# First half row of a scan moved from tile (0, 0) to tile (0, 1), and a new order behind the last tile

## The chip, the cores and the metric

One Trainium2 chip, all 8 cores. Each core runs the same program on its own sequence; no core talks to another. The metric is the device time of the slowest core in microseconds, median of the runs.

## What is computed

Input `x` has shape (8, 512, 256). Core c takes sequence c. All arithmetic is float32. In outline:

```python
xn = layernorm(x)
x  = x + L0_attn(xn) + L0_ffn(xn)
xn = layernorm(x)
x  = x + L1_attn(xn) + L1_ffn(xn)

def L0_attn(xn):                      # state space layer, 512 inner rows, 16 states
    xb, z = split(norm(xn) @ in_w + in_b)
    xa = silu(conv4(xb))
    B, C = split(xa @ bc_w + bc_b)                        # 16 rows each
    dt = clip(softplus((xa @ dtr_w + dtr_b) @ dt_w + dt_b), 0.001, 0.1)
    for n in 16 states:               # a scan over the 512 steps for each
        h_n = scan(exp(-(n+1) * dt), mean(dt) * B_n * xa)
    return (sum_n h_n * C_n) * silu(z) @ out_w + out_b

def L0_ffn(x):                        # two layers of local attention and a gated FFN
    for l in 0, 1:
        q, k, v = split(shift(x) @ wqkv[l]);  q, k = rotary(l2norm(q)), rotary(l2norm(k))
        x = x + local_attention(q, k, v, window 128) @ wo[l]
        x = x + gated_gelu_ffn(layernorm(shift(x)))
```

`L1_attn` and `L1_ffn` form the second stage of the kernel, which the change doesn't touch.

## The kernel before

**Two stages.** Stage one (0 to 284 us) runs L0_attn and L0_ffn together, stage two the rest. Each engine has its own program, written out by hand in one order; semaphores carry what one engine needs of another. An engine waits at the head of its queue, so the place of an instruction in the text decides what stands behind it.

**Attention tiles.** Stage one runs over eight tiles, (l, t) with l = 0, 1 for the layer and t = 0 to 3 for 128 rows. In tile g, TensorE does scores, q projection of the next tile, transposes of the first two pairs of heads (`turn_p`), v projection, transposes of the other two pairs, k projection, attention, `turn_qk` of the next tile and the output product `attend_out` ("wo"). VectorE takes the row maxima of the scores (L1216), inverts the row sums, rotates q and k of the next tile (`rotate`: three instructions each; GpSimd's `scale_qk` ends them), scales the attention output (`normalize_out`) and adds the output product to the rows (`add_rows`). ScalarE does the exponentials, the squares of q and k, and most copies out of PSUM. The FFN of tile g - 2 runs inside tile g.

**The scan in half rows.** The 16 states times 4 chunks of 128 inner rows are cut into 32 half rows (`HALVES`), numbered j: state n = j // 2, chunks 0, 1 or 2, 3. A half row takes: GpSimd `inputs(j)` (L1388, B row times xa, 128 x 1024), ScalarE `write_decays(j)` (two exponentials into PSUM), VectorE `scans` (two instructions, L1140) and `weigh_states` (one, L1064, times the C row in PSUM that TensorE makes in `ssm_row`), GpSimd `sums(j)` (L1403). `POINTS` names, for each j, the place in the order at which it is due: ahead of the change j = 0 at part D of tile (0, 0), then four in each of the seven other tiles (parts A to D), then three behind the last tile ("tail"). `scans(point)`, `weigh_states(point)`, `decays(point)`, `ssm_row(point)` and `rows(point)` do something only if the point is in the list. `half_row` is scans and weighing together.

**Tile (0, 0)** also makes the step sizes dt: TensorE the dt product (`ssm_rates`), VectorE `rate_inputs` (L1109, four instructions), ScalarE `rates`, VectorE `clip_rates`, TensorE their mean, VectorE `split_rows`: first the B rows times the mean (SyncE stores them and loads them back as rows for all partitions, `load_row`), then five instructions which split the C rows into three bfloat16 parts for `ssm_row`.

**Behind the last tile** VectorE does the half rows j = 29 to 31, the FFN of tiles (1, 2) and (1, 3) (`hidden`; `norm_starts` and `norm_ends`, L1079, for the layer norm), `last_gates` (the silu gates times the last C row, ahead of need) and `stage_two_rates` (two small instructions for stage two). GpSimd's `gates` are L1421, its `sums` L1403. TensorE does the FFN and then the scan's output product (`ssm_out`).

Of the kernel before, what the change touches and what calls it, by code (L numbers as in the profile page):

```python
# [220 lines left out]

POINTS = [(0, 0, "D")] + [tile + (part,) for tile in ATT[1:] for part in "ABCD"] + [("tail", i) for i in range(3)]
HALF_AT = {point: j for j, point in enumerate(POINTS)}
HALVES = 2 * NS
SLOTS = 4
# [45 lines left out]
def stage_one(nc, ctx, block, ps, mem, w, consts):  # L271
# [271 lines left out]
    def _(pe):  # L543
# [198 lines left out]
        for g, (l, t) in enumerate(ATT):  # L742
# [6 lines left out]
            if ahead:  # L749
                project(*ahead, "q")  # L750
            turn_p(l, t, range(2))
            ssm_row((l, t, "A"))
            if ahead:
# [41 lines left out]
    def _(act):  # L795
# [90 lines left out]
        def decays(point):  # L886

            j = HALF_AT.get(point)
            if j is None:
                return  # L890
            if j == 0:
                write_decays(0)
            if j + 1 < HALVES:
                write_decays(j + 1)
# [19 lines left out]
        def attention(l, t):  # L914
            g = l * NT + t
# [21 lines left out]
            for p in range(PAIRS):  # L937
                exps(p)
            if ahead:
                square(*ahead, 0)  # L940
# [27 lines left out]
            if g:  # L968
                ffn_features(*ATT[g - 1])
            decays((l, t, "D"))  # L970

# [87 lines left out]
    def _(dve):  # L1059
# [57 lines left out]

        def split_rows():
            FB.emptied(dve, ("BCR",))
            tt(bcr[:, 0, :], bcr[:, 0, :], MB.filled(dve, ("mean",))[0:NS, :], ALU.mult)\  # L1120
                .then_inc(MB.emptied_sem["dve"], 1)
            rows, part = bcr[:, 1, :], rounded[:, 0, :]
            chain(nc.vector.tensor_copy(bc3[0:NS, 0, :], rows))
            chain(tt(left, rows, bc3[0:NS, 0, :], ALU.subtract))
            chain(nc.vector.tensor_copy(part, left))
            nc.vector.tensor_copy(bc3[32:32 + NS, 0, :], part)
            tt(bc3[64:64 + NS, 0, :], left, part, ALU.subtract).then_inc(c_split, 1)
# [82 lines left out]
        def attention(l, t):  # L1210
            g = l * NT + t
            lo = 0 if t else P
            ahead = ATT[g + 1] if g + 1 < TILES else None
            for p in range(PAIRS):
                bank = split3(FB.filled(dve, ("s", l, t, p)), 2)
                nc.vector.tensor_reduce(nmax[:, p, :], bank[:, :, lo:], AX, ALU.max, negate=True)\  # L1216
                    .then_inc(smax_ready, 1)
            scans((l, t, "A"))
            if g == 0:
                rate_inputs()  # L1220
            FB.emptied(dve, ("s", l, t, PAIRS - 1))
# [16 lines left out]
            if g == 0:  # L1238
                split_rows()
            if g:  # L1240
                norm_ends(*ATT[g - 1])
            weigh_states((l, t, "B"))
            normalize_out(l, t)
            weigh_states((l, t, "C"))
            if behind(g):
# [89 lines left out]
        weigh_states(("tail", 0))  # L1335
        last_gates()
        for b in range(HIDDEN_BANKS):
            hidden(1, 2, b)
        norm_starts(1, 3)
        stage_two_rates()  # L1340
        norm_ends(1, 3)
        half_row(("tail", 1))
        add_rows(("down", 1, 2), 2)
        scans(("tail", 2))
# [7 lines left out]
    def _(pool):  # L1352
# [52 lines left out]
        def rows(point):  # L1405
            j = HALF_AT.get(point)
            if j is None:
                return
            if j == 0:
                for i in range(SLOTS):  # L1410
                    inputs(i)
            sums(j)
            if j + SLOTS < HALVES:
                inputs(j + SLOTS)
# [17 lines left out]
        scale_qk(0, 0)  # L1432
        for g, (l, t) in enumerate(ATT):
            if g + 1 < TILES:
                scale_qk(*ATT[g + 1])
            for part in "ABCD":
                rows((l, t, part))
# [784 lines left out]
```

## Time and profile before

| | |
|---|---|
| median of 3 runs | 461.83 us (460.32 to 463.55) |
| profiled execution | 462.05 us |
| its span, from first to last instruction, slowest core (3) | 460.3 us |
| spans of the 8 cores | 452.7 to 460.3 us |
| mean granted TensorE clock of the cores | 0.970 to 0.981 |
| busy: TensorE, VectorE, ScalarE, GpSimd | 89%, 66%, 56%, 53% |
| chain that ended last | TensorE 70%, VectorE 13%, ScalarE 8%, DMA 3% |

All times below are of core 3. In a timeline row the columns are start, duration, engine, line, operation, output and inputs, number; in brackets is the idle time of the engine before it and what ended it. PE is TensorE, DVE VectorE, ACT ScalarE, POOL GpSimd, SP SyncE. Rows of the chain have start, duration and the work. The granted clock is a share of full speed.

### The profile page before, as it was taken

The page shows a single profiled execution, that of the slowest core. Times are in us where ns is not written, and L with a number is a line of the kernel's source. Part 1 is how long each engine was busy: PE and PEld are TensorE (multiplying, and loading weights), DVE is VectorE, ACT ScalarE, POOL GpSimd, SP SyncE. Part 2 cuts the span into 40 slices and gives each one's busy share as a digit, 9 for nine tenths or more (in the row PEclk, how much of TensorE's full clock was granted, in tenths as well). Part 3 has the DMA queues.
Part 4 walks back from the last instruction along what each step waited for, and adds up shares of the span by engine and source line. Part 5 has one row for each costly group of instructions (what it writes and reads, how often), then busy time and mean ns, then how long its engine had stood idle before and what let it go on. Part 6 is the DMA issues. An engine that isn't in the chain of part 4 may idle for free.

```text
span 460.3 us, 6553 instructions; the slowest of 8 cores (452.7 to 460.3 us)
## 1 busy us (share of the span) xinstructions
PE 410.3 (89%) x2334; PEld 274.3 (60%) x2334; DVE 302.6 (66%) x509; ACT 259.9 (56%) x592; POOL 243.6 (53%) x140
## 2 busy tenths in 40 slices
PE   0699978689999889999986879998999999999997
PEld 0344435457768576767765767445455445877785
DVE  4392578989899999989958896720678105533321
ACT  1368755758687777868656766333387442343122
POOL 0194038497798999699788964226312004312420
PEclk9999898989999999999997979999999999999999
DMA  6878712001013101004148253000000000000000
GB/s 144 217 204 190 211 57 61 27 22 37 9 38 140 36 23 36 25 30 65 8 123 280 75 187 93 1 0 1 0 1 1 0 0 1 0 1 13 13 1 23
DMA packets 29350, 27.53 MB, mean 60 GB/s; under 512 B 14359, under 2 KB 24166, under 8 KB 29318
## 3 DMA queue, kind: packets, MB, share of 16 engines
q1 hardware_dynamic: 29318, 27.11, 21.8%
q8 instruction: 19, 0.31, 0.3%
q14 instruction: 13, 0.11, 0.1%
HBM read 25.50 MB, written 0.56 MB: 57 GB/s over the span
## 4 chain that ended last, share of the span: by engine, by line
PE 70%; DVE 13%; ACT 8%; issue 3%; DMA 3%; POOL 2%; SPq 1%; DVEq 0%; ACTq 0%; POOLq 0%
PE ps L1691 35%; PE ps L545 30%; DVE one_st L1140 3%; PE ps L554 2%; DMA one_xs<-one_xf 2%; PE ps L664 1%; DMA one_xs<-in_L_attn_x 1%; DVE one_scratch L1064 1%; DVE one_ssq L1203 1%; DVE one_qk L1064 1%; ACT L181 1%; PE ps L1699 1%; DVE one_hid L1299 1%; ACT one_dt L798 1%; DVE one_xs L1079 1%
## 5 line engine op out<-in xcount | busy, mean ns | idle before, releaser
L1388 POOL TENSOR_TENSOR one_st<-one_brow,one_xa 128x1024 f32<-128x1024 f32 x32 | 75.2, 2355 | 11.4 <-DMA one_brow<-rows_b 7.5
L1140 DVE TENSOR_TENSOR_SCAN one_st<-ps,one_st 128x512 f32<-128x512 f32 x64 | 74.5, 1206 | 1.8 <-POOL one_st L1388 1.8
L1403 POOL TENSOR_TENSOR one_y<-one_y,one_st 128x1024 f32<-128x1024 f32 x29 | 68.5, 2362 | 3.8 <-DVE one_st L1064 3.8
L545 PEld LDWEIGHTS ps<-one_hid,one_w 128*128 128x128 f32 (+1 forms) x384 | 46.0, 189 | 4.7 <-issue 2.2
L545 PE MATMUL ps<-one_hid,one_w 128*128 128x128 f32 (+1 forms) x384 | 47.9, 286 | 0.9 <-ACT one_hid L798 0.9
L545 PE MATMUL ps<-one_wqkv,one_hT 128*128 128x512 f32 x96 | 46.5, 610 | 2.4 <-ACT one_sm L798 2.4
L798 ACT ACTIVATE ps<-one_dt 128x512 f32<-128x512 f32 x64 | 36.4, 602 | 6.9 <-DVE one_st L1140 6.9
L1373 POOL TENSOR_TENSOR one_qk<-one_qk,one_scratch 128x1024 f32<-128x1024 f32 x8 | 18.9, 2360 | 34.0 <-DVE one_scratch L1064 34.0
L181 ACT ACT_TABLE_LOAD x26 | 33.4, 1283 | 5.8 <-PE ps L1691 3.9
L798 ACT ACTIVATE one_sm<-ps,one_nmax 128x256 f32<-128x256 f32 (+1 forms) x64 | 27.7, 457 | 14.0 <-DVE one_nmax L1216 14.0
L1064 DVE TENSOR_TENSOR one_st<-one_st,ps 128x1024 f32<-128x1024 f32 x29 | 35.1, 1211 | 0.2
L2134 POOL TENSOR_TENSOR two_vt<-two_v,two_decay_k 128x1024 f32<-128x1024 f32 x3 | 6.6, 2206 | 47.1 <-PE ps L1691 29.8
L2134 POOL TENSOR_TENSOR two_ogg<-two_og,two_gate 128x512 f32<-128x512 f32 x8 | 10.1, 1273 | 39.5 <-DVE two_og L1978 39.5
L1216 DVE TENSOR_REDUCE one_nmax<-ps 128x2 f32<-128x512 f32 (+1 forms) x32 | 18.4, 619 | 15.3 <-PE ps L545 15.1
L545 PEld LDWEIGHTS ps<-one_wqkv,one_hT 128*128 128x128 f32 x96 | 17.5, 195 | 17.4 <-issue 13.5
L545 PE MATMUL ps<-one_w,one_hid 128*128 128x256 f32 (+2 forms) x96 | 25.0, 403 | 2.0 <-DVE one_hid L1299 2.0
L545 PEld LDWEIGHTS ps<-one_w,one_hid 128*128 128x128 f32 (+2 forms) x96 | 17.4, 195 | 8.0 <-issue 3.7
L664 PEld LDWEIGHTS ps<-one_ident,one_sm 128*128 128x128 f32 x112 | 12.5, 141 | 15.1 <-DVE one_scratch L1064 9.5
L1378 POOL TENSOR_TENSOR one_qk<-one_qk,one_rnorm 128x1024 f32<-128x1024 f32 x8 | 15.3, 1909 | 10.5 <-ACT one_rnorm L798 10.2
L545 PE MATMUL ps<-one_wo,one_oT 128*128 128x256 f32 x64 | 18.3, 438 | 2.1 <-ACT one_kT L798 1.7
L545 PE MATMUL ps<-one_hid,one_vv 128*64 128x128 f32 x224 | 15.7, 297 | 4.9 <-DVE one_hid L1299 4.9
L664 PE MATMUL ps<-one_ident,one_sm 128*128 128x128 f32 x112 | 15.7, 277 | 4.6 <-DVE one_scratch L1064 3.7
(220 smaller groups left out, 873.7 us busy)
## 6 DMA issues: line engine op xcount, KB each, us to landing
one_brow<-rows_b SPq DMA_DIRECT2D x16, 256.0 KB, 3.6
one_wqkv<-in_L_ffn_wqkv SPq DMA_DIRECT2D x2, 1536.0 KB, 9.7
one_w<-in_L_ffn_w SPq DMA_DIRECT2D x2, 1364.0 KB
one_w<-in_L_ffn_w SPq DMA_DIRECT2D x2, 640.0 KB
one_in_w<-in_L_attn_in_w SPq DMA_DIRECT2D x1, 1024.0 KB, 7.9
one_wo<-in_L_ffn_wo SPq DMA_DIRECT2D x2, 512.0 KB, 9.6
two_wq<-in_L_attn_Wq SPq DMA_DIRECT2D x1, 1024.0 KB, 7.0
two_w1t<-in_W_turned SPq DMA_DIRECT2D x1, 1024.0 KB, 15.7
```

The source lines that it names most:

```text
L181: self.nc.scalar.preload_act_table_set(self.now)
L545: return pe.matmul(out, lhsT, rhs, start=first, stop=last)
L664: last = pe.transpose(bank[:, h, k, :], sm[:, p, h, k * P:(k + 1) * P], ident)
L798: return nc.scalar.activation(out, src, func, **kw)
L1064: return nc.vector.tensor_tensor(out, a, b, op)
L1140: nc.vector.tensor_tensor_scan(s, decay[:, i % 2, :], s, 0.0, ALU.mult, ALU.add).then_inc(scanned, 1)
L1216: nc.vector.tensor_reduce(nmax[:, p, :], bank[:, :, lo:], AX, ALU.max, negate=True)\
L1373: nc.gpsimd.tensor_tensor(qk[:], qk[:], sq[:], ALU.add).then_inc(rotated, 1)
L1388: nc.gpsimd.tensor_tensor(st[:, slot:slot + 2, :], row, xa[:, 2 * half:2 * half + 2, :], ALU.mult)\
L1403: nc.gpsimd.tensor_tensor(rows, rows, st[:, slot:slot + 2, :], ALU.add).then_inc(y_added, 1)
L1691: return pe.matmul(out, lhsT, rhs, start=first, stop=last)
L2134: return nc.gpsimd.tensor_tensor(out, a, b, op)
```

## The change

Five edits:

- The point of half row j = 0 is (0, 1, "first") instead of (0, 0, "D"). On VectorE it is done whole (two scans and the weighing) behind the row maxima of tile (0, 1), ahead of that tile's scans A. TensorE makes its C row after the first two pairs of transposes. ScalarE's decays for j = 0 stay at the end of tile (0, 0); those for j = 1 come behind the exponentials of tile (0, 1). GpSimd's first four `inputs` stay where they were in time; its wait for the weighing and the fifth input come at the head of tile (0, 1).
- `rate_inputs` stands ahead of the row maxima of tile (0, 0).
- `split_rows` is cut in two. The B rows (`mean_rows`) stay; the split of the C rows comes behind `normalize_out`.
- Behind the last tile `last_gates` moves from ahead of the hidden products to between `norm_starts` and `norm_ends`.
- `stage_two_rates` moves from ahead of `norm_ends` to behind the half row of ("tail", 1).

```diff
-POINTS = [(0, 0, "D")] + [tile + (part,) for tile in ATT[1:] for part in "ABCD"] + [("tail", i) for i in range(3)]
+POINTS = [(0, 1, "first")] + [tile + (part,) for tile in ATT[1:] for part in "ABCD"] + [("tail", i) for i in range(3)]
...
             turn_p(l, t, range(2))
+            ssm_row((l, t, "first"))
             ssm_row((l, t, "A"))
...
-            if j == 0:
-                write_decays(0)
             if j + 1 < HALVES:
                 write_decays(j + 1)
...
             for p in range(PAIRS):
                 exps(p)
+            decays((l, t, "first"))
...
             if g:
                 ffn_features(*ATT[g - 1])
+            else:
+                write_decays(0)
             decays((l, t, "D"))
...
-        def split_rows():
+        def mean_rows():
             FB.emptied(dve, ("BCR",))
             tt(bcr[:, 0, :], bcr[:, 0, :], MB.filled(dve, ("mean",))[0:NS, :], ALU.mult)\
                 .then_inc(MB.emptied_sem["dve"], 1)
+
+        def split_rows():
             rows, part = bcr[:, 1, :], rounded[:, 0, :]
...
+            if g == 0:
+                rate_inputs()
             for p in range(PAIRS):
                 bank = split3(FB.filled(dve, ("s", l, t, p)), 2)
                 nc.vector.tensor_reduce(nmax[:, p, :], bank[:, :, lo:], AX, ALU.max, negate=True)\
                     .then_inc(smax_ready, 1)
+            half_row((l, t, "first"))
             scans((l, t, "A"))
-            if g == 0:
-                rate_inputs()
...
             if g == 0:
-                split_rows()
+                mean_rows()
             if g:
                 norm_ends(*ATT[g - 1])
             weigh_states((l, t, "B"))
             normalize_out(l, t)
+            if g == 0:
+                split_rows()
             weigh_states((l, t, "C"))
...
         weigh_states(("tail", 0))
-        last_gates()
         for b in range(HIDDEN_BANKS):
             hidden(1, 2, b)
         norm_starts(1, 3)
-        stage_two_rates()
+        last_gates()
         norm_ends(1, 3)
         half_row(("tail", 1))
+        stage_two_rates()
         add_rows(("down", 1, 2), 2)
...
-            if j == 0:
-                for i in range(SLOTS):
-                    inputs(i)
             sums(j)
...
         for g, (l, t) in enumerate(ATT):
+            rows((l, t, "first"))
             if g + 1 < TILES:
                 scale_qk(*ATT[g + 1])
+            if g == 0:
+                for i in range(SLOTS):
+                    inputs(i)
             for part in "ABCD":
                 rows((l, t, part))
```

## Rows read from the trace of the kernel before

**Rows 1.** The page, busy time, share of span and instructions of each engine

```profile
PE 410.3 (89%) x2334; PEld 274.3 (60%) x2334; DVE 302.6 (66%) x509; ACT 259.9 (56%) x592; POOL 243.6 (53%) x140
```

**Rows 2.** The chain that ended last in order of time: start, us, what

```profile
70.96 7.04 PE ps L545 x45
...
79.27 2.13 DVE one_st L1140 x2
```

**Rows 3.** Timeline, all engines, first part of tile (0, 0): rates and rotation

```profile
45.01 3.67 PE L545 MATMUL ps<-one_bcr,one_dt_w 16*128 16x512 f32 x8
...
52.22 2.72 DVE L1109 TENSOR_SCALAR one_dt<-ps,one_col 128x512 f32<-128x512 f32 x4
...
54.66 0.60 ACT L798 ACTIVATE one_scratch<-ps 128x512 f32<-128x512 f32 x1 [1.15 <-PE ps L545]
...
55.35 0.69 DVE L1064 TENSOR_TENSOR one_qk<-ps,one_rope 128x512 f32<-128x512 f32 x1 [0.30 <-PE ps L664]
```

**Rows 4.** Timeline, all engines, end of tile (0, 0)

```profile
66.17 1.96 POOL L1378 TENSOR_TENSOR one_qk<-one_qk,one_rnorm 128x1024 f32<-128x1024 f32 x1
66.40 2.27 DVE L1064 TENSOR_TENSOR one_hid<-one_bcr,one_bc 16x512 f32<-16x512 f32 x1
...
68.19 1.09 PE L554 MATMUL ps<-one_ident,one_qk 128*128 128x128 f32 x8 [2.06 <-POOL one_qk L1378]
...
70.17 0.69 DVE L1064 TENSOR_TENSOR one_oT<-ps,one_oT 128x512 f32<-128x512 f32 x1
...
70.96 3.62 PE L545 MATMUL ps<-one_wo,one_oT 128*128 128x256 f32 x8 [1.68 <-ACT one_kT L798]
72.69 2.34 DVE L1140 TENSOR_TENSOR_SCAN one_st<-ps,one_st 128x512 f32<-128x512 f32 x2 [1.83 <-POOL one_st L1388]
...
75.26 1.22 DVE L1064 TENSOR_TENSOR one_y<-one_st,ps 128x1024 f32<-128x1024 f32 x1
```

**Rows 5.** Timeline, all engines, tile (0, 1): transposes, k product, rotation of k, turned q

```profile
83.54 1.09 PE L664 MATMUL ps<-one_ident,one_sm 128*128 128x128 f32 x8 [0.50 <-DVE one_scratch L1064]
...
84.47 1.88 PE L545 MATMUL ps<-one_wqkv,one_hT 128*128 128x512 f32 x4
...
87.53 0.67 DVE L1064 TENSOR_TENSOR one_qk<-ps,one_rope 128x512 f32<-128x512 f32 x1
...
93.98 1.24 PE L554 MATMUL ps<-one_ident,one_qk 128*128 128x128 f32 x8 [3.23 <-POOL one_qk L1378]
```

**Rows 6.** Windows: length, busy us of PE, PEld, DVE, ACT, POOL; clock, DMA, GB/s

```profile
70.00:72.00 2.00, 1.04 (x3) 0.89 (x4) 0.83 (x2) 0.97 (x2) 1.69 (x1) 0.73 0.07 27
...
94.00:96.00 2.00, 2.00 (x12) 1.91 (x13) 2.00 (x2) 1.32 (x3) 2.00 (x1) 0.70 0.00 0
```

**Rows 7.** Timeline, all engines, tile (1, 3) and what comes behind it

```profile
245.84 2.36 POOL L1403 TENSOR_TENSOR one_y<-one_y,one_st 128x1024 f32<-128x1024 f32 x1
...
247.58 0.77 DVE L1079 TENSOR_SCALAR one_xs<-one_xs,one_mv,one_rstd 128x256 f32<-128x256 f32 x1
...
262.10 1.22 DVE L1064 TENSOR_TENSOR one_scratch<-one_xb,ps 128x1024 f32<-128x1024 f32 x1 [0.30 <-PE ps L545]
...
263.83 2.37 POOL L1403 TENSOR_TENSOR one_y<-one_y,one_st 128x1024 f32<-128x1024 f32 x1
...
266.22 2.36 DVE L1079 TENSOR_SCALAR one_xs<-one_xs,one_mv,one_rstd 128x256 f32<-128x256 f32 x1
266.27 2.17 POOL L1421 TENSOR_TENSOR one_y<-one_y,one_xb 128x1024 f32<-128x1024 f32 x1
...
270.06 8.41 PE L545 MATMUL ps<-one_hid,one_w 128*128 128x128 f32 x48 [0.90 <-ACT one_hid L798]
...
277.06 2.60 DVE L1064 TENSOR_TENSOR one_y<-one_y,one_st 128x512 f32<-128x512 f32 x2
...
278.39 7.17 PE L545 MATMUL ps<-one_out_w,one_y 128*128 128x256 f32 x32
```

**Rows 8.** The instructions of line 1079: count, ns min/median/max, first and last start

```profile
L1079 DVE TENSOR_SCALAR one_xs<-one_xs,one_mv,one_rstd x12: 389/407/2364, 9.9 to 266.2; 128x256 f32<-128x256 f32 x12
```

## The prediction

> **What bounds the kernel now.** I read the page first: TensorE is busy 89% of the span [rows 1], so only time in which TensorE waits, or runs at the lower of its two clock levels, can be won. Second, the chain of waits in order of time: between 70 and 90 us, and again near 266 us, it leaves TensorE. At 70.96 us it enters a stretch that begins with the output product of tile (0, 0), and at 79.27 us it goes over to VectorE's scans [rows 2]. Third, the timeline of these places [rows 3, 4, 5, 7] and the granted clock [rows 6]. The second stage, from 284 us on, is not touched. The reader should look, in each row, at the end of one instruction and the start of what it lets go.
>
> **Part 1, step sizes (rate_inputs) ahead of the row maxima in tile (0, 0).** Four VectorE instructions, 2.72 us, move from behind the maxima to ahead of them. Their source, the dt product, is finished at 45.01 + 3.67 = 48.7 us, so the last ends near 49.4 us, when VectorE is idle and the first maximum is not yet due. What do they free? The reciprocal, then the rotation at 55.35 us. But that rotation needs ScalarE's square of 54.66 to 55.26 us, which waits for TensorE [rows 3]. Worth 0.0 us; bounds 0 and 0.1 (the gap from square to rotation).
>
> **Part 2, split_rows behind normalize_out.** Before, mean_rows and the five instructions that split the C rows stand ahead of normalize_out, which therefore runs from 70.17 to 70.86 us, and the output product starts at 70.96 us. TensorE was done with the turned q and k at 68.19 + 1.09 = 69.28 us. The profile names ScalarE's copy of kT as the releaser; but the product doesn't read kT, and 70.96 us follows VectorE's end by 0.10 us, so I take VectorE [rows 4]. After the change normalize_out can run at about 66.2 us, so the product starts at 69.3 us: 1.66 us earlier. The five split instructions now lie behind it. The subtraction took 2.27 us because it ran beside GpSimd's multiplication of 66.17 to 68.13 us, and ended 0.54 us after that [rows 4]; moved behind 66.9 us they meet the same GpSimd instruction, and end near 70.5 us, hidden behind the product. Nothing waits for the split any more: the C row is asked for in tile (0, 1).
>
> The product itself took 3.62 us [rows 4], while four matmuls with as many columns in all took 1.88 us at 84.47 us [rows 5]. The difference, 1.74 us, is the clock: between 70 and 72 us 0.73 of full was granted, that is, a switch from 2.4 to 1.2 GHz [rows 6]. TensorE had done only 1.09 us of work between idle stretches of 2.06 and 1.68 us [rows 4]. The second of these is what this part removes. I take it that the clock then stays up, bounds 0 and 1.74 us gained; all eight cores show 3.35 to 3.75 us for this product, one pattern. So the output product would end at 71.2 us instead of 74.6 us, 3.4 us earlier; the scores and row maxima of tile (0, 1) follow it.
>
> **Part 3, the first half row moves to tile (0, 1).** Two scans (2.34 us with their overlap, 2.25 us from start to the next start) and one weighing (1.22 us, step 1.13 us) leave the end of tile (0, 0) [rows 4]. There they cost next to nothing: VectorE waited for GpSimd and TensorE anyway. They now stand behind the row maxima of tile (0, 1), ahead of the next scans, which are on the chain at 79.27 us [rows 2]. The cover is gone, and the cost is 2.25 + 1.13 = 3.4 us on the path maxima, scans, rotation of q, transposes of the last pairs, rotation of k, GpSimd's scaling, turned q and k. Queued behind: on VectorE the reciprocal and both rotations; on ScalarE write_decays(1) stands ahead of the square of q and waits for the second scan, which costs about 1.5 us of ScalarE's lead but ends before the square is needed; on TensorE the C row of 0.4 us runs while it would wait. GpSimd's four inputs (b times xa) keep their time, as they wait for a DMA; the fifth and scaling for the next tile wait for the weighing, long before the scaling is due. SyncE's row loads come behind earlier shift DMAs: sooner, if anything.
>
> Sum for parts 2 and 3: -3.4 + 3.4 = 0.0 us, or +1.7 us if the clock falls as before.
>
> One new stall remains. The transposes at 83.54 us started after TensorE had stood idle for 0.50 us, when rotated q had freed a bank [rows 5]. With 3.4 us more of VectorE work in between, and its own work 3.4 us earlier, it sits idle some 3.6 us (0.5 + 3.4, less the C row's 0.4 us that now falls into it). An idle stretch of 3.23 us ahead of 93.98 us [rows 5] ended with the clock at 0.70 and below [rows 6]. If that comes here too, the k product runs at about 3.3 us instead of 1.88 us, and with ScalarE's square it is ready up to 1.2 us after VectorE would reach it (in the old order VectorE reached it at 87.53 us, the product having ended at 86.35 us [rows 5]). I take +0.8 us; bounds 0 and 1.3.
>
> **Part 4, the tail.** The old order is last_gates, hidden products, statistics of tile (1, 3), the second stage's rates, norm_ends. norm_ends took 2.36 us from 266.22 us, beside GpSimd's gate multiplication of 266.27 to 268.44 us [rows 7]; the same instruction has a median of 0.41 us over 12 [rows 8]. New order: hidden products, statistics, last_gates, norm_ends, half_row, rates. last_gates (1.22 us) leaves the front, so statistics end near 264.2 us, ScalarE's root takes its 0.5 us under last_gates, and norm_ends is issued near 265.4 us. Now GpSimd is in its sum of 263.83 to 266.20 us. norm_ends waits for its end, but it is first in line ahead of the gates; it ends near 266.5 us instead of 268.58 us: 2.1 us gained. The hidden products of tile (1, 3), at 270.06 us, follow it at a fixed distance, the output product at 278.39 us follows them [rows 7], and VectorE's half row too, so 2.1 us reach the end. Bounds: 0 (GpSimd's gates win again) and 4.4 (below).
>
> The rows show norm_ends lasting until just behind GpSimd's instruction, twice: 0.14 us behind it at 268.58 us, and 0.15 us behind it at 248.35 us [rows 7]. The Trainium skill, SBUF — State Buffer, section "SBUF: two separate sides", states that some VectorE instructions and GpSimd's share a port as a lock, and that whichever starts first keeps it to its end. The trace agrees with the lock, with these numbers; its recorded starts (266.22 and 266.27 us) would give the port to VectorE, which did not get it.
>
> The rates now speak against the change: they are issued as GpSimd starts the half row's sum, and may wait for all of it, as a sum lasts 2.37 us [rows 7]. VectorE's last additions, which ended at 279.66 us, would be 2.1 us earlier without such a wait and 0.3 us later with it, at about 280.0 us. Half of the 32 output matmuls (3.6 of 7.17 us) waits for them: 283.6 us against 285.56 us [rows 7]. So the gain would be 1.9 rather than 2.1 us: a small matter here.
>
> **Sum.** 0.0 (parts 1 to 3) + 0.8 (k product) - 2.1 (tail) = -1.3 us. The profiled execution was 462.05 us (span 460.3 us and 1.75 us around it), which gives 460.75 us. The median of the three runs is 0.22 us lower than that execution, so I say 460.5 us.
>
> **The rivals.**
> 1. The clock falls at the output product of tile (0, 0) as before. For it: 2.06 us idle and 1.09 us of work ahead are unchanged. Against it: the product follows at once. Then +1.7 + 1.2 - 2.1 = +0.8 us, 462.7 us: slower than before. It decides once the product takes over some 3 us; the half row's 3.4 us are then not paid back. Chance 0.22.
> 2. GpSimd's gates win the port from norm_ends again. For it: at 266.22 us VectorE was 0.05 us ahead and lost. Against it: it now waits from 265.4 us on, and the norm_ends of 247.58 us, issued while GpSimd was busy, ran as soon as that instruction ended, ahead of GpSimd's next [rows 7]. By the rule of the Trainium skill named above the same two outcomes are possible, and the first to start decides. Tail 0.0: 462.7 us. Chance 0.13.
> 3. The clock stays up everywhere. In the tail the 48 hidden matmuls took 8.41 us [rows 7], and 6144 columns at 1.88 us per 2048 [rows 5] would be 5.6 us. Then VectorE's additions bound: 279.66 - 2.1 + 3.6 = 281.2 us against 285.56 us, -4.4 us, and with nothing lost at the k product 457.7 us. For it: the first idle stretch in the tail shrinks as last_gates leaves. Against it: the waits for norm_ends and for ScalarE behind it remain. Chance 0.15.
> 4. The change does not do what it says in tile (0, 0): the product was held by something else than normalize_out, as the releaser that the profile names suggests, and starts at 70.96 us as before. Against it: the 0.10 us between VectorE's end and its start. Then nothing pays for the half row: +3.4 + 1.2 - 2.1 = +2.5 us, 464.6 us. Chance 0.05.
>
> My forecast has 0.45. Executions of the kernel before differ by 3.2 us, so about 1% (4.6 us) is what a measurement can tell from no change. The range of 457.3 to 464.2 us takes in rivals 1 to 3 and leaves some 2 in 10 for that spread. Faster by over 1% (below 457.2 us) needs rival 3 and a good run: 0.10. Slower by over 1% (above 466.4 us) needs rivals 1 and 2 and more: 0.03. Within 1%: 0.87.
>
> **What would show it.** In tile (0, 0): rate inputs before 49.5 us and no other change of the rotation; output product right behind the turned k; its duration near 1.9 us (right) or 3.5 us (rival 1). In tile (0, 1): maxima some 3.4 us earlier, then four scans and a weighing, TensorE idle about 3.6 us ahead of the transposes, and GpSimd's addition near 90 us as before. In the tail: norm_ends ending within 0.4 us of GpSimd's sum, and the hidden products 2.1 us earlier in relation to the last half row's scans. The forecast is wrong if GpSimd's addition in tile (0, 1) comes 2 us or more later, or if norm_ends still lasts 2.4 us.

## The result, and the profile after

In 20 runs of each the kernel before took 461.46 us (median) and the changed one 460.56 us. The ratio is 0.9956, 95% interval 0.9938 to 0.9973: some 2 us less (1.2 to 2.9), and within 1% of no change. The forecast was 460.5 us.

Some executions find cores of this chip at a granted clock of 0.92 or less where the others have 0.97: the ratios leave these executions out (7 of the 20 of the changed kernel, whose other 13 have a median of 459.72 us), and so do the core values below, which are of cores with a mean clock of some 0.96 or more, called undisturbed.

A page shows one core. To see where time went on all eight I cut each core at five marks: the first turned q of tile (0, 0) on TensorE; GpSimd's addition of k's halves in tile (0, 1) (L1373 before, L1380 after); TensorE's output products of tiles (1, 2) and (1, 3); and the first transposes of stage two. Between them lie segments A, B, C, D.

| us | opening | A | B | C | D | stage two | span |
|---|---|---|---|---|---|---|---|
| core 3 before | 68.19 | 21.41 | 136.13 | 28.56 | 32.11 | 173.87 | 460.3 |
| core 3 after | 69.06 | 22.45 | 135.78 | 27.32 | 30.20 | 173.86 | 458.7 |
| difference | +0.87 | +1.04 | -0.34 | -1.24 | -1.91 | -0.01 | -1.6 |
| median of 8 before | 66.03 | 21.61 | 136.14 | 27.36 | 31.91 | 173.86 | |
| median of 8 after | 65.47 | 22.45 | 135.79 | 25.68 | 29.08 | 173.86 | |

The change touches A and D and, through the clock, B. D has two levels before, some 32 us on five cores and 30.3 us on three, so its median makes the gain look large: in the mean of the eight cores D falls by 2.1 us (31.4 to 29.3). A and B together are 158.3 us before and 158.0 us after in the mean, 157.8 and 158.2 us in the median: what A loses B gives back in large part. Opening and C vary with transfers: C holds VectorE's wait for a DMA in tile (1, 3), 4.59 us on core 3 before and 3.22 us after.

The page after, busy line and the chain's shares:

```profile
PE 410.5 (90%) x2334; PEld 273.2 (60%) x2334; DVE 302.2 (66%) x509; ACT 259.6 (57%) x592; POOL 243.8 (53%) x140
...
PE 71%; DVE 13%; ACT 5%; DMA 4%; issue 3%; POOL 2%; SPq 1%; DVEq 0%; ACTq 0%; POOLq 0%
```

No engine's work changed [rows 1]. Only places differ. Tile (0, 0) after, core 3, timeline by engine (rates and reciprocal on VectorE, the square on ScalarE; then the end of the tile on VectorE and TensorE):

```profile
46.12 1.54 DVE L1111 TENSOR_SCALAR one_dt<-ps,one_col 128x512 f32<-128x512 f32 x2 [8.71 <-PE ps L545]
...
49.59 0.75 DVE L1111 TENSOR_SCALAR one_dt<-ps,one_col 128x512 f32<-128x512 f32 x1 [0.95 <-PE ps L545]
...
55.59 0.60 ACT L799 ACTIVATE one_scratch<-ps 128x512 f32<-128x512 f32 x1 [0.65 <-PE ps L545]
...
67.10 0.69 DVE L1066 TENSOR_TENSOR one_oT<-ps,one_oT 128x512 f32<-128x512 f32 x1 [0.88 <-PE ps L545]
67.71 1.57 DVE L1127 CAST one_bc<-one_bcr 16x512 bf16<-16x512 f32 x1
...
69.06 1.09 PE L554 MATMUL ps<-one_ident,one_qk 128*128 128x128 f32 x8 [2.00 <-POOL one_qk L1385]
69.99 1.89 PE L545 MATMUL ps<-one_wo,one_oT 128*128 128x256 f32 x8
```

normalize_out is done at 67.79 us, and the output product follows the turned q and k with no idle time, at 1.89 us instead of 3.62 us [rows 4]. Seven of the eight cores show 1.89 us. Then tile (0, 1):

```profile
73.44 1.29 DVE L1222 TENSOR_REDUCE one_nmax<-ps 128x2 f32<-128x512 f32 x2 [1.03 <-PE ps L545]
...
76.28 2.33 DVE L1144 TENSOR_TENSOR_SCAN one_st<-ps,one_st 128x512 f32<-128x512 f32 x2
78.70 1.22 DVE L1066 TENSOR_TENSOR one_y<-one_st,ps 128x1024 f32<-128x1024 f32 x1
...
84.20 1.21 PE L664 MATMUL ps<-one_ident,one_sm 128*128 128x128 f32 x8 [3.89 <-DVE one_scratch L1066]
85.20 3.50 PE L545 MATMUL ps<-one_wqkv,one_hT 128*128 128x512 f32 x4
...
89.42 0.69 DVE L1066 TENSOR_TENSOR one_qk<-ps,one_rope 128x512 f32<-128x512 f32 x1 [1.15 <-PE ps L545]
...
98.09 2.19 PE L545 MATMUL ps<-one_wo,one_oT 128*128 128x256 f32 x8
```

The half row stands between maxima and scans A; TensorE idles 3.89 us (0.50 before), and its k product runs at the lower clock: 0.51 of full between 85 and 87 us. In tile (0, 0) the clock is up instead, 1.00 between 70 and 72 us (0.73 before [rows 6]):

```profile
70.00:72.00 2.00, 2.00 (x12) 1.52 (x10) 1.39 (x4) 1.85 (x4) 0.92 (x1) 1.00 0.43 158
...
85.00:87.00 2.00, 2.00 (x6) 0.97 (x5) 1.93 (x5) 0.89 (x3) 0.00 (x0) 0.51 0.00 0
```

The tail after, core 3:

```profile
264.03 0.43 DVE L1072 BATCH_NORM_STATS2 one_stat<-one_xs 128x6 f32<-128x256 f32 x1 [0.35 <-DMA one_xs<-one_xf]
264.82 1.22 DVE L1066 TENSOR_TENSOR one_scratch<-one_xb,ps 128x1024 f32<-128x1024 f32 x1
265.96 2.38 DVE L1081 TENSOR_SCALAR one_xs<-one_xs,one_mv,one_rstd 128x256 f32<-128x256 f32 x1
...
271.83 0.17 DVE L1268 TENSOR_SCALAR two_rate<-two_rate 128x24 f32<-128x24 f32 x1
...
263.57 2.37 POOL L1410 TENSOR_TENSOR one_y<-one_y,one_st 128x1024 f32<-128x1024 f32 x1
266.02 2.17 POOL L1425 TENSOR_TENSOR one_y<-one_y,one_xb 128x1024 f32<-128x1024 f32 x1
271.99 2.36 POOL L1410 TENSOR_TENSOR one_y<-one_y,one_st 128x1024 f32<-128x1024 f32 x1 [3.80 <-DVE one_st L1066]
...
268.39 0.44 PE L554 MATMUL ps<-one_ident,one_xs 128*128 128x128 f32 x2 [2.57 <-DVE one_xs L1081]
269.73 7.17 PE L545 MATMUL ps<-one_hid,one_w 128*128 128x128 f32 x48 [0.90 <-ACT one_hid L799]
```

On this core norm_ends is issued 0.02 us behind the end of GpSimd's sum (265.94 us) and still waits for all of the gates, as in [rows 7]. On the other seven cores it starts before the sum ends and is over within 0.3 us of that end. So the page shows the one core on which norm_ends lost its turn.

### The profile page after: what moved, and what is told of

Read it like the earlier page. It is cut to its first block, busy times and chain, and to the rows that moved or that the text cites. A ratio compares the mean times of both kernels' runs of the same rounds, so it can differ in the third digit from the quotient of the medians.

```text
span 458.7 us, 6553 instructions; the slowest of 8 cores (450.8 to 458.7 us)
## 1 busy us (share of the span) xinstructions
PE 410.5 (90%) x2334; PEld 273.2 (60%) x2334; DVE 302.2 (66%) x509; ACT 259.6 (57%) x592; POOL 243.8 (53%) x140
## 4 chain that ended last, share of the span: by engine, by line
PE 71%; DVE 13%; ACT 5%; DMA 4%; issue 3%; POOL 2%; SPq 1%; DVEq 0%; ACTq 0%; POOLq 0%
PE ps L1699 35%; PE ps L545 30%; DVE one_st L1144 4%; DMA one_xs<-one_xf 3%; PE ps L554 3%; PE ps L664 1%; DVE one_scratch L1066 1%; DMA one_xs<-in_L_attn_x 1%; DVE one_qk L1066 1%; DVE one_ssq L1207 1%; PE ps L1707 1%; ACT one_dt L799 1%; DVE one_xs L1081 1%; DVE one_nmax L1222 1%; ACT one_sm L799 1%
## 5 line engine op out<-in xcount | busy, mean ns | idle before, releaser
L545 PE MATMUL ps<-one_wqkv,one_hT 128*128 128x512 f32 x96 | 47.7, 624 | 2.3 <-ACT one_sm L799 2.3
L545 PEld LDWEIGHTS ps<-one_hid,one_w 128*128 128x128 f32 (+1 forms) x384 | 44.7, 185 | 4.6 <-issue 2.2
L545 PE MATMUL ps<-one_hid,one_w 128*128 128x128 f32 (+1 forms) x384 | 46.6, 281 | 0.9 <-ACT one_hid L799 0.9
L1380 POOL TENSOR_TENSOR one_qk<-one_qk,one_scratch 128x1024 f32<-128x1024 f32 x8 | 18.9, 2358 | 36.5 <-DVE one_scratch L1066 36.5
L545 PEld LDWEIGHTS ps<-one_kT,one_qT 64*128 64x128 f32 x224 | 14.6, 197 | 6.3 <-issue 6.3
```

What stands on the lines that cost most here:

```text
L545: return pe.matmul(out, lhsT, rhs, start=first, stop=last)
L1380: nc.gpsimd.tensor_tensor(qk[:], qk[:], sq[:], ALU.add).then_inc(rotated, 1)
```

## The experiments

Unless said otherwise each is the kernel before with one part of the diff, of which the main lines are shown, and "before" is the kernel before on the same chip in the same hour.

**Parts 1 to 3 alone, and part 4 alone.** The diff's first half, then its second half.

> Only parts 1 to 3 (rate inputs, split_rows, first half row); the tail keeps the old order. Segment A is the time from the first transposes of q in tile (0, 0) to GpSimd's addition of q and k in tile (0, 1): 21.6 us before, 22.45 us after, medians of 8 cores. Segment D is the time from the output product of tile (1, 3) to the first transposes of stage two: 31.9 us before, 29.1 us after. My theory: A 22.4, D 31.9, the whole 0.5 to 0.9 us slower than before. Rival (the head is what won, by shift DMAs that leave earlier, and by a shorter DMA wait in tile (1, 3)): 1 to 2 us faster than before.

> Only part 4 (last_gates behind the statistics, the second stage's rates behind the half row). My theory: segment A 21.6 us as before, segment D 29.1 us as after, the whole 2 to 3 us faster than before, and faster than the full change by 0.8 us. Rival (the head is what won): no faster than before by more than 0.5 us.

Head alone: ratio 1.0003 (0.9977 to 1.0029). Tail alone: 0.9934 (0.9908 to 0.9959). So the gain is the tail's, and of the head neither a gain nor a loss shows. With the head A is 22.43 to 22.46 us on all eight cores and B 134.48 us (median, 136.14 before); D stays at 32.20 us. The head was expected to cost 0.5 to 0.9 us: A's loss came, but B gave it back. With the tail D is 30.18 us (28.57 to 31.23) where 29.1 us was expected, A 21.68 us. The ratio says some 3 us, and D fell by only 1.7 us in the median; where the rest comes from is not shown.

**The split alone.** `split_rows` behind normalize_out; the half row stays in tile (0, 0).

```diff
             if g == 0:
-                split_rows()
+                mean_rows()
...
             normalize_out(l, t)
+            if g == 0:
+                split_rows()
```

> Only the split behind normalize_out; the first half row stays at the end of tile (0, 0). My theory: the output product starts 1.7 us earlier and takes 1.9 us, but the two scans of the half row still wait for GpSimd's first input and stand ahead of the row addition and of the row maxima on VectorE, so segment A stays within 21.1 to 21.6 us: the split gains nothing until the half row leaves. Rival (split and half row add up): segment A 3.4 us shorter, 18.2 us.

The product of tile (0, 0) follows the turned q at once and lasts 1.89 us on six cores, yet the first maxima of tile (0, 1) start 8.7 us behind the turned q (median; 8.5 us before). Core 0, VectorE, GpSimd, and TensorE:

```profile
69.54 2.34 DVE L1142 TENSOR_TENSOR_SCAN one_st<-ps,one_st 128x512 f32<-128x512 f32 x2 [2.25 <-POOL one_st L1392]
...
73.24 2.48 DVE L1218 TENSOR_REDUCE one_nmax<-ps 128x2 f32<-128x512 f32 x4
...
67.09 9.33 POOL L1392 TENSOR_TENSOR one_st<-one_brow,one_xa 128x1024 f32<-128x1024 f32 x4 [2.25 <-DMA one_brow<-rows_b]
...
72.34 0.59 PE L545 MATMUL ps<-one_window,one_ident_bf 128*128 128x512 bf16 x2 [2.88 <-DVE one_xf L1064]
```

VectorE sits in front of the scans of j = 0, which wait for GpSimd's first input, and that for a DMA; the 3.4 us won on TensorE turn into an idle stretch of 2.88 us. A is 21.91 us in the median (21.1 to 21.6 us expected; 21.61 us before): nothing gained. The one execution took 463.91 us.

**The half row alone,** without the split.

```diff
-POINTS = [(0, 0, "D")] + [tile + (part,) for tile in ATT[1:] for part in "ABCD"] + [("tail", i) for i in range(3)]
+POINTS = [(0, 1, "first")] + [tile + (part,) for tile in ATT[1:] for part in "ABCD"] + [("tail", i) for i in range(3)]
...
+            half_row((l, t, "first"))
             scans((l, t, "A"))
```

> Only the first half row in tile (0, 1); the split stays ahead of normalize_out. My theory: the output product of tile (0, 0) starts 1.7 us behind the transposes and takes 3.6 us as before, and the half row's 3.4 us plus about 1 us for the k product at the lower clock come on top: segment A about 25 to 26 us. Rival (the half row was already on the path at the end of tile (0, 0)): segment A below 23 us.

On the six undisturbed cores A is 27.25 to 28.19 us, 5.6 to 6.6 us over before and beyond the 25 to 26 us that I expected, and the output product of tile (0, 0) still stands behind its gap and lasts 3.75 us. From the first maxima to GpSimd's addition it is 18.8 to 19.0 us instead of 13.2 us: the half row's 3.4 us and the stall that it makes are paid, and nothing pays them back. So parts 2 and 3 are worth something only together: the split makes TensorE early, and moving the half row lets VectorE follow.

**Part 1 alone.** `rate_inputs` ahead of the maxima.

> The kernel before with part 1 alone: rate_inputs ahead of the row maxima of tile (0, 0). Each core is cut at marks on TensorE and GpSimd; segment A runs from the first turned q of tile (0, 0) to GpSimd's addition of tile (0, 1), and was 21.6 us in the kernel before (median of the 8 cores). My theory (it moves VectorE's work into idle time and frees nothing, because the rotation of q waits for ScalarE's square): the last of the four rate instructions starts near 49.5 us, the rotation of q still starts about 0.1 us behind the end of the square, output product of tile (0, 0) behind a gap of about 1.7 us and 3.6 us long, A 21.6 us within 0.4, total equal to before within 0.3%. Rival (step sizes sooner let ScalarE's rates and the mean run sooner, and with them everything to normalize_out): normalize_out of tile (0, 0) starts at least 0.3 us sooner behind the turned q, A at most 21.1 us.

A on the undisturbed cores is 21.4 to 22.8 us, the product takes 3.57 to 3.75 us behind its gap: nothing to see of a gain. Three of the six cores lie above the 21.2 to 22.0 us that I expected (22.7 to 22.8 us), as three of eight do before (22.2 to 22.7 us). The total stays open.

**The tail's two edits apart.** First only `last_gates` is moved.

```diff
-        last_gates()
...
         norm_starts(1, 3)
+        last_gates()
         stage_two_rates()
         norm_ends(1, 3)
```

Then only the rates, with last_gates where it was.

```diff
         norm_starts(1, 3)
-        stage_two_rates()
         norm_ends(1, 3)
         half_row(("tail", 1))
+        stage_two_rates()
```

> The kernel before with one edit of the tail: last_gates between the statistics and the rates of stage two; the rates stay ahead of norm_ends. Segment D runs from the output product of attention tile (1, 3) to the first transposes of stage two: 31.9 us in the kernel before, 29.1 us with all of the change (medians of 8 cores). Theory one (moving last_gates is the whole gain, the rates cost nothing where they stand): norm_ends ends with GpSimd's sum, lasts under 1.6 us on most cores, D 29 to 30 us. Theory two (the rates wait for the end of GpSimd's sum, norm_ends is issued behind the gates' start and waits for those too): a rate instruction lasts over 0.5 us, norm_ends 2.3 us or more on most cores, D 31.3 to 32.2 us.

> The kernel before with the other edit of the tail alone: the rates of stage two behind the half row of (tail, 1); last_gates stays ahead of the hidden products. Segment D (output product of attention tile (1, 3) to the first transposes of stage two) was 31.9 us in the kernel before. Theory one (the order of norm_ends and GpSimd's gates is decided by some tenths of a us, and taking 0.2 us of rates away ahead of norm_ends is enough): norm_ends starts before GpSimd's sum ends and ends within 0.4 us of that end on at least 5 cores, D 29.5 to 30.5 us. Theory two (the statistics come too late by last_gates' 1.2 us, so the norm_ends is issued behind the gates' start anyway): norm_ends still lasts 2.2 us or more on at least 5 cores, D 31.5 to 32.2 us.

Only last_gates: norm_ends lasts 2.27 to 2.37 us on the four undisturbed cores and gets no turn ahead of the gates on any of the eight; D is 30.0 to 32.4 us. Core 3, VectorE and GpSimd:

```profile
259.44 1.62 DVE L1261 TENSOR_SCALAR two_rate<-two_rate 128x24 f32<-128x24 f32 x1
...
261.05 2.37 DVE L1079 TENSOR_SCALAR one_xs<-one_xs,one_mv,one_rstd 128x256 f32<-128x256 f32 x1
...
258.68 2.35 POOL L1403 TENSOR_TENSOR one_y<-one_y,one_st 128x1024 f32<-128x1024 f32 x1
261.10 2.17 POOL L1421 TENSOR_TENSOR one_y<-one_y,one_xb 128x1024 f32<-128x1024 f32 x1
```

Only the rates: on seven cores norm_ends starts before the sum's end and is over within 0.3 us of it, D 29.32 us (median of six). Core 7:

```profile
265.79 0.41 DVE L1079 TENSOR_SCALAR one_xs<-one_xs,one_mv,one_rstd 128x256 f32<-128x256 f32 x1 [0.51 <-ACT one_rstd L798]
...
263.64 2.35 POOL L1403 TENSOR_TENSOR one_y<-one_y,one_st 128x1024 f32<-128x1024 f32 x1
266.07 2.17 POOL L1421 TENSOR_TENSOR one_y<-one_y,one_xb 128x1024 f32<-128x1024 f32 x1
...
269.60 5.73 PE L545 MATMUL ps<-one_hid,one_w 128*128 128x128 f32 x48 [0.90 <-ACT one_hid L798]
```

So the rates held norm_ends. A rate instruction on 24 elements per partition, 0.17 us when alone, lasted 1.62 us, to just behind the end of GpSimd's sum; behind it come two tiny ones, and then norm_ends is 0.02 us late for its turn. Before, six of the eight cores show the same (a rate instruction of 0.68 to 2.08 us); on core 5 the rates waited for the gates too, and core 7 lost the turn by waiting for ScalarE's root. Core 3:

```profile
265.52 0.70 DVE L1261 TENSOR_SCALAR two_rate<-two_rate 128x24 f32<-128x24 f32 x1
266.15 0.15 DVE L1265 TENSOR_SCALAR two_unit<-two_unit 128x2 f32<-128x2 f32 x1
```

The rates take the turn that norm_ends needs. Moving last_gates 1.2 us out of the way does not help, because the rates wait for the same end (on one core for that of the gates). The exception is core 2 of that run: its rates took 0.17 us, and norm_ends, behind last_gates, was still 0.15 us late.

**GpSimd's order instead of VectorE's.**

```diff
-        gates(slice(2, IC), HALVES - 4, rest_gated)
         rows(("tail", 1))
+        gates(slice(2, IC), HALVES - 4, rest_gated)
```

> The kernel before with one edit on GpSimd and none on VectorE: behind the last tile GpSimd's sum of the half row of (tail, 1) stands ahead of its first block of gates instead of behind it. GpSimd then waits for VectorE's half row, which stands behind norm_ends, so it holds nothing while norm_ends runs. Theory one (norm_ends lasted 2.36 us only because GpSimd's multiplication held what both need): norm_ends lasts at most 0.8 us on at least 6 cores, the hidden products of tile (1, 3) come 1.5 to 2 us sooner, segment D (output product of attention tile (1, 3) to the first transposes of stage two) falls from 31.9 us to 29.5 to 30.5 us, and the total by 1.5 to 2.4 us (ratio 0.995 to 0.997), if the gates, now some 2 us later on GpSimd, are still done before VectorE's last additions need them. Theory two (norm_ends is slow for another reason, such as its own operands): it still lasts over 2 us, D 31.9 us or more. Theory three (the later gates become the bound): norm_ends short, hidden products sooner, but the last additions and the output product of the scan start behind GpSimd's last gates, D 31 us or more.

norm_ends lasts 0.40 or 0.41 us and the hidden products of tile (1, 3) 5.73 us on all eight cores, and yet D is 33.16 us (30.70 to 35.79). Core 0:

```profile
261.55 0.40 DVE L1079 TENSOR_SCALAR one_xs<-one_xs,one_mv,one_rstd 128x256 f32<-128x256 f32 x1
...
265.60 2.37 POOL L1403 TENSOR_TENSOR one_y<-one_y,one_st 128x1024 f32<-128x1024 f32 x1 [4.08 <-DVE one_st L1064]
267.92 5.89 POOL L1421 TENSOR_TENSOR one_y<-one_y,one_xb 128x1024 f32<-128x1024 f32 x3
...
272.45 8.83 PE L545 MATMUL ps<-one_out_w,one_y 128*128 128x256 f32 x32 [2.91 <-POOL one_y L1421]
```

The third theory: the stall moves to GpSimd, which idles 4.08 us and then makes the output product wait. The undisturbed cores average 457.4 us (24 of them) against 457.3 us before (34).

**The half row further back; GpSimd's gates cut in two; the changed kernel again.** Built on the changed kernel. ScalarE's decays for the half row move behind its square of q (not shown).

```diff
-            half_row((l, t, "first"))
-            scans((l, t, "A"))
+            if g != 1:
+                scans((l, t, "A"))
...
                 rotate(*ahead, 0)
+            if g == 1:
+                half_row((l, t, "first"))
+                scans((l, t, "A"))
```

The second has, beside this, the cut:

```diff
-        gates(slice(2, IC), HALVES - 4, rest_gated)
+        for c in range(2, IC):
+            gates(slice(c, c + 1), HALVES - 4, rest_gated)
```

> The changed kernel with its moved half row further back: in tile (0, 1) VectorE does reciprocal and rotation of q right behind the row maxima, and only then the half row (two scans, one weighing) and scans A; ScalarE's decays for it stand behind its square of q. In the changed kernel TensorE idled 3.9 us ahead of the transposes of the last pairs and the k product then took 3.5 us at the lower clock. Segment A (first turned q of tile (0, 0) to GpSimd's addition of tile (0, 1)) was 22.45 us there, 21.6 us in the kernel before. My theory (the half row's 3.4 us ahead of the rotation of q made the idle stretch, and this the slow k product): no idle stretch above 1 us ahead of those transposes, k product 1.88 us, A 20.5 to 21.7 us, total 0.8 to 1.5 us under the changed kernel. Rival (the half row behind the rotation of q delays the rotation of k and GpSimd's scaling by the same time, so that only the place of the stall moves): rotation of k waits for nothing, but comes as late as before, A 22.2 us or more, total as the changed kernel's.

> As the run with the half row behind the rotation of q, and GpSimd's gates behind the last tile cut in two instructions of half the width (512 instead of 1024 elements). Where norm_ends misses its turn by some hundredths of a us, it then waits for one short instruction (some 1.1 us) and not for 2.2 us. Theory (GpSimd's instruction holds what both need to its own end, and no longer): norm_ends lasts at most 1.6 us on each core on which it is issued behind the gates' start; segment D (output product of attention tile (1, 3) to the first transposes of stage two) 28 to 29.5 us, highest core at most 30.3 us against 31.2 us in the changed kernel; total equal to the run without the cut or up to 1 us faster. Rival (VectorE gets no turn between two GpSimd instructions of one kind that follow at once, and waits for both): norm_ends 2.2 us or more on such cores, nothing gained.

> The changed kernel itself once more, so that the two versions built on it are compared on one chip. Expected: 0.3 to 0.7% faster than the kernel before, A 22.4 us, D 29 us (segments as in the other runs), norm_ends under 1.6 us on at least 6 of 8 cores.

Half row further back: no idle stretch (0.25 us) and a k product of 1.88 us, as my theory said, but A is 23.57 us on all eight cores, as the rival said. The weighings and scans now stand ahead of k's rotation, which starts at 89.56 us on core 3, 9.08 us behind the start of the k product:

```profile
79.55 1.09 PE L664 MATMUL ps<-one_ident,one_sm 128*128 128x128 f32 x8 [0.25 <-DVE one_scratch L1066]
80.48 1.88 PE L545 MATMUL ps<-one_wqkv,one_hT 128*128 128x512 f32 x4
...
87.31 2.34 DVE L1144 TENSOR_TENSOR_SCAN one_st<-ps,one_st 128x512 f32<-128x512 f32 x2
89.56 0.67 DVE L1066 TENSOR_TENSOR one_qk<-ps,one_rope 128x512 f32<-128x512 f32 x1
```

B falls to 134.48 us with it, since the output product of tile (0, 1) lasts 1.89 us. A and B together are 158.0 to 158.1 us on every core; in the changed kernel 156.9 (two cores) to 158.6 us, before 157.4 to 159.9 us.

The cut was tried by one core only: elsewhere norm_ends was in time, or the clock was low. On core 4 it was issued 0.37 us behind the sum's end and lasted 0.95 us, to just behind the end of the first short instruction (one of the two took 1.09 us, the other 1.31 us); in the run without the cut a core that was 0.35 us late took 2.04 us. GpSimd and VectorE there:

```profile
261.72 2.36 POOL L1428 TENSOR_TENSOR one_y<-one_y,one_xb 128x512 f32<-128x512 f32 x2
...
262.01 0.95 DVE L1081 TENSOR_SCALAR one_xs<-one_xs,one_mv,one_rstd 128x256 f32<-128x256 f32 x1
```

That speaks for the theory, on one core. D did not fall as expected: 27.44 to 30.94 us; the hidden matmuls lasted 8.6 us on three cores, and these three have the longest D, 30.7 to 30.9 us. The repeat of the changed kernel gave A 22.3 to 22.5 us on five of six undisturbed cores and D 27.2 to 30.8 us. On its core 1 A was 21.19 us: behind the same idle stretch of 3.89 us the k product took 1.88 us, so the clock did not always fall there. No ratio can be given for these three; undisturbed cores averaged 454.4 us (further back), 454.2 us (with the cut), 454.8 us (changed kernel) and 456.4 us (before). The first three are not told apart.

**Half row further back, last_gates back in front, rates moved.**

> Head: the half row behind the rotation of q, as in the run of that name. Tail: last_gates back ahead of the hidden products as in the kernel before, only the rates of stage two stay moved. In the runs so far the 48 hidden matmuls of tile (1, 3) took 5.73 us where TensorE had been idle under 0.7 us ahead of the transposes of its normalized rows, and 7.1 to 8.7 us where it had been idle 0.73 us or more; with the rates alone moved that idle time was 0.0 on 5 of 6 undisturbed cores, with all of the change 0.2 to 2.6 us. Theory (last_gates behind the hidden products opens an idle stretch on TensorE and gives its gain back through the clock): idle at most 0.3 us and 5.73 us on at least 6 undisturbed cores; segment D (output product of attention tile (1, 3) to the first transposes of stage two) 28.0 to 29.5 us; A and B together 158.05 us on each core; total 0.993 of before (0.990 to 0.996), as good as all of the change or better. Rival (with last_gates back, norm_ends is issued too late for its turn and loses to the gates): norm_ends over 1.5 us behind the gates' start on most cores, D 30 us or more, total 0.997 or more.

TensorE idles 0.0 us ahead of the transposes and the hidden matmuls last 5.73 us on six cores. The rival falls: norm_ends starts before the sum's end on all eight. But D is 29.3 us (median), no better than the changed kernel's 29.08 us: I take it that what the clock gives is what last_gates in front costs, which these runs do not show apart. And the premise was wrong. Two cores here idled 0.31 and 0.58 us and took 7.36 us, the run of the head alone has 0.27 us of idling with 8.15 us, and core 2 of the kernel before, which I had at hand, 0.12 us with 8.25 us. The length of the idle stretch ahead alone does not decide the clock; what else does stays open, and so does the total. No version of mine is shown to beat the changed kernel; the tail alone (0.9934) lies beside it (0.9956) with intervals that overlap.

## Why the prediction was right, and where it was not

The total was right: forecast -1.3 us, measured some -2.0 us (-1.2 to -2.9). That 460.5 us lies beside the median of all 20 executions, 460.56 us, is chance: the 13 undisturbed ones have 459.72 us. On the profiled core what the change touches gives +1.04 (A) - 0.34 (B) - 1.91 (D) = -1.2 us; the rest of the -1.6 us is the opening and the DMA wait. That -1.2 us is so near to -1.3 us is luck in part, since the largest term, the tail's, came about in another way than I said. Step by step:

- **Part 1** nothing, right. The rotation still waited for ScalarE's square.
- **Part 2** right: output product 0.93 us behind the start of the turned q instead of 2.77 us, and 1.73 us shorter. The releaser in brackets was the wrong one, and the 0.10 us between an end and a start the right clue. The first maxima of tile (0, 1) came 3.8 us sooner behind the turned q (8.21 to 4.38 us; 4.1 us in the median), a little more than the 3.4 us of the sum.
- **Part 3** right in its mechanism: idle 3.89 us for some 3.6, k product 3.50 us for some 3.3. From the first maxima to GpSimd's addition it cost 4.9 us (13.2 to 18.07 us) where 3.4 + 0.8 = 4.2 us was forecast. That A's median rose by 0.84 us, beside +0.8 forecast, is these two errors cancelling. What it left out: the low clock at 94 to 96 us, a row that I read only as a likeness, goes up as well. The output product of tile (0, 1), whose row before stands here, went from 3.26 to 2.19 us on core 3, and B's median from 136.14 to 135.79 us. So the head as a whole cost less than forecast.

```profile
95.44 3.26 PE L545 MATMUL ps<-one_wo,one_oT 128*128 128x256 f32 x8
```

- **Part 4** is the step that failed, though its size looks right (-2.1 forecast; -1.91 on core 3, -2.1 in the mean of the cores). I gave the gain to last_gates, "norm_ends is issued near 265.4 us". It was issued at 265.96 us. The statistics had a new wait, 0.35 us for the DMA that brings tile (1, 3)'s rows back, and last_gates now stood between them and norm_ends. What wins the turn is the other edit, the rates, in which I saw only a risk. I had not read their row of before: 0.70 us for 24 elements. As to the risk, the rates took 0.17 us, since they are issued 0.16 us before GpSimd's sum starts.
- On core 3 the 1.91 us came without the turn: norm_ends was issued 0.60 us sooner behind the output product of tile (1, 3) (11.34 against 11.94 us), and the hidden matmuls took 7.17 instead of 8.41 us. That second term I had only in rival 3.
- The totals of rivals 3 and 4 start from 462.05 us and not, as the forecast does, from 461.83 us: 457.4 and 464.3 us would have been of one piece. Neither changes a chance.

**The rivals.** 1 did not come: the product ran at the full clock on seven cores; core 1 shows 3.06 us and an A of 24.12 us, the longest. 2 came on one core of eight, the slowest. 3 came in its tail on one core: core 1 with 5.73 us for the hidden matmuls. 4 is out, by the 0.93 us. My test "wrong if norm_ends still lasts 2.4 us" was badly put: on the page it does, and the gain is there. A turn won by tenths of a us has to be read on all cores.

## What to carry to other kernels

Where two engines take turns, look at what stands directly ahead of the instruction that must not miss its turn: a tiny instruction that needs the same turn holds it as long as a large one. Work that is moved off one engine's idle time is worth something only if the engine that waits for it is early too (split and half row, each alone: nothing, and 6 us lost). And a stall ahead of a product costs twice where the granted clock falls with it, so cost every idle stretch with the rows at the lower clock behind it, and take it as a bound, as one core here kept the full clock behind 3.89 us of idling.

## What the runs showed of the hardware

**The turn is decided where GpSimd's instruction ends.** In 13 profiles (all but the run with GpSimd's other order), 104 cores, norm_ends was issued 51 times between 0.06 and 2.46 us before the end of the sum, and each time it was over 0.15 to 0.35 us behind that end. 43 times it was issued 0.02 to 0.78 us behind the sum's end, and each time it lasted until GpSimd's next instruction was over. On seven more the rates had waited for the gates, and on three norm_ends had its turn ahead of the sum. GpSimd's recorded start is 0.08 us behind the sum's end, so at 0.02 us VectorE is first by the records and still loses.

The recorded end is not exact either. Three of the 51 were issued 0.06, 0.06 and 0.17 us before the recorded end of the addition (L1431 after) that stands ahead of the sum, lost that turn and waited for the whole sum; one that was issued 0.20 us before it won. The third, core 4 of the changed kernel, was issued 0.12 us ahead of the sum's recorded start:

```profile
261.97 1.28 POOL L1431 TENSOR_TENSOR one_xf<-one_xf,one_xs 128x512 f32<-128x512 f32 x1
263.20 2.34 POOL L1410 TENSOR_TENSOR one_y<-one_y,one_st 128x1024 f32<-128x1024 f32 x1
...
263.08 2.61 DVE L1081 TENSOR_SCALAR one_xs<-one_xs,one_mv,one_rstd 128x256 f32<-128x256 f32 x1
```

The Trainium skill, SBUF — State Buffer, section "SBUF: two separate sides", has whichever starts first keep the port to its end. The trace agrees with the lock; by the recorded starts "first" fails by up to 0.12 us. So a turn that is won by less than some 0.2 us in the records is not safe.

**Two of VectorE's instructions that read PSUM did not wait**: on core 3 after, the scans of 91.42 us (2.33 us for two) ran beside GpSimd's addition of 91.51 us, and the weighing of 93.98 us (1.21 us) beside its scaling of 93.95 us, both at their usual durations.

**Cores differ by place.** In the run with the half row further back VectorE's wait for the DMA in tile (1, 3) was 0.8 to 2.1 us on the even cores and 3.5 to 5.0 us on the odd ones, and the odd cores were 4.4 to 7.3 us longer (456.0 to 457.7 against 450.4 to 451.6 us). In 32 of 41 undisturbed runs the slowest core was an odd one. The change does not touch that wait, which on the odd cores is longer than all that the change gains.
